# Where a kernel's unread matrix products go during setup and the first units, and who clears the masked blocks

## The diff under test

Unread products of setup go to the second bank of `sc[1]` instead of the next aux bank, so they do not wait for an aux bank. Their first batch before the maxima grows from 6 to 28, and two are put ahead of each later maximum of setup. In units 0 to 2 the fillers are single parts named "keep", which write to the score pair used next; `spread` puts them two by two ahead of later scores and the rest ahead of a values part. Step 0 of unit 0 has a filling aim of its own no longer, and in its steps 0 and 1 two keeps follow each part beside the scores. VectorE clears the diagonal blocks of the first three steps of unit 3 too.

```diff
@@ -80,11 +80,17 @@
 NORM_TILES = [range(0, 4), range(4, 8)] + [range(TPB * b, TPB * b + TPB) for b in range(1, B)]
 PIECES = 13
-SCATTERS = (1, 2)
+CLEAR_FROM, CLEAR_UNTIL = (1, 0), (3, SECOND)
 SCATTER_FROM, SCATTER_STEPS = 9, 20
 VECTOR_NORMS = 3
 BESIDE_M = 3
 ROUTE = 12
+def scatters_in(n, s):
+    return CLEAR_FROM <= (n, s) < CLEAR_UNTIL
 def blocks_of(f):
@@ -136,10 +142,12 @@
     parts += [("qk", 0, j, c) for c in range(2) for j in range(2)]
     parts += [("relay", 0)] + [("fetch", e) for e in range(E)] + [("relay", 1)]
     parts += [("vg", 0), ("stats", 2), ("vg", 1), ("vg", 2), ("stats", 3), ("norm", 2), ("norm", 3)]
-    parts.append(("warm", -1, 0, 6))
+    parts.append(("warm", -1, 0, 28))
     early = maxima()[:EARLY_M]
     for i, x in enumerate(early):
         parts.extend(AHEAD.get(i, []))
+        if i > 0:
+            parts.append(("warm", -1, i, 2))
         parts.extend(with_negations([x]))
         if i + 1 == HALF_M + 1:
             parts.append(("rows", 0, 0))
@@ -221,7 +229,8 @@
         parts.append(("step", n, s))
         only = [x for x in group if x[0] == "max"]
         parts.extend(row_phase(n, s, only[:4]))
-        parts.extend(x for x in group if x not in only[:4])
+        for i, x in enumerate(y for y in group if y not in only[:4]):
+            parts.extend([x] + ([("keep", n, s, 100 + 2 * i + k) for k in range(2)] if n == 0 and s < 2 else []))
         if s == 0 and not f:
             late_values()
         if nf and s in (8, 9):
@@ -281,8 +290,6 @@
 def aim(n, s):
-    if (n, s) == (0, 0):
-        return 0
     return 2900 if n in GROUP_OF else 3300 if n == UNITS - 1 else 4000
@@ -311,9 +318,29 @@
         end = next((j for j in range(i + 1, len(parts)) if parts[j][0] == "step" or parts[j][0] == "hidden"), len(parts))
         n, s = x[1:]
         short = aim(n, s) - sum(array_use(y) for y in parts[i:end])
-        if short > 0:
+        if short > 0 and n < FFN_UNIT[0]:
+            out.extend([("keep", n, s, k) for k in range(-(-short // FILL))])
+        elif short > 0:
             out.append(("warm", n, s, -(-short // FILL)))
-    return out
+    return spread(out)
+def spread(parts):
+    out, held = [], []
+    for x in parts:
+        if x[0] == "keep" and x[3] < 100:
+            held.append(x)
+            continue
+        if x[0] == "scores" and len(held) > 3:
+            out.extend(held[:2])
+            held = held[2:]
+        elif x[0] == "values":
+            out.extend(held)
+            held = []
+        out.append(x)
+    return out + held
 def schedule():
@@ -337,6 +364,7 @@
          "project": "D", "rows_in": "D", "down": "D"}
 AUX = [x for x in SCHED if x[0] in FREES]
 AUXI = {x: i for i, x in enumerate(AUX)}
+NEXT_PAIR = {x: next(y for y in SCHED[i:] if y[0] in ("scores", "hidden")) for i, x in enumerate(SCHED) if x[0] == "keep"}
 NEXT_AUX = {x: next((y for y in SCHED[i:] if y[0] in FREES), None) for i, x in enumerate(SCHED) if x[0] == "warm"}
 D_AFTER = {x: sum(FREES[y[0]] == "D" for y in AUX[:i + 1]) for i, x in enumerate(AUX)}
 A_AFTER = {x: sum(FREES[y[0]] == "A" for y in AUX[:i + 1]) for i, x in enumerate(AUX)}
@@ -349,8 +377,8 @@
 VALS = {x: i for i, x in enumerate(x for x in SCHED if x[0] == "values")}
 EVAC = {x: i for i, x in enumerate(x for x in SCHED if x[0] == "evacuate")}
-SELS = {x: i for i, x in enumerate(x for x in SCHED if x[0] == "scores" and x[2] in DIAG and x[1] not in SCATTERS)}
-CLEARS = {x: i for i, x in enumerate(x for x in SCHED if x[0] == "scores" and x[2] in DIAG and x[1] in SCATTERS)}
+SELS = {x: i for i, x in enumerate(x for x in SCHED if x[0] == "scores" and x[2] in DIAG and not scatters_in(*x[1:3]))}
+CLEARS = {x: i for i, x in enumerate(x for x in SCHED if x[0] == "scores" and x[2] in DIAG and scatters_in(*x[1:3]))}
 TURNS = {x: i for i, x in enumerate(x for x in SCHED if x[0] == "turn")}
 PROJ = {x: i for i, x in enumerate(x for x in SCHED if x[0] == "project")}
 ROWS = {x: i for i, x in enumerate(x for x in SCHED if x[0] == "rows")}
@@ -911,7 +939,7 @@
                     c, pieces = SUB[s]
                     if pieces[0][0] == 0 and ("evacuate", n - 1 + c, 1 - c) in EVAC:
                         pe.wait_ge(ot_evac, EVAC["evacuate", n - 1 + c, 1 - c] + 1)
-                    if s in DIAG and n in SCATTERS:
+                    if s in DIAG and scatters_in(n, s):
                         pe.wait_ge(cleared, both(CLEARS, n, s))
                     elif s in DIAG:
                         pe.wait_ge(sel_done, both(SELS, n, s))
@@ -927,13 +955,20 @@
                 elif what == "warm":
                     unit = NEXT_AUX[part]
-                    if unit:
-                        aux_free(unit)
+                    if part[1] < 0:
                         src = kT[0] if part[2] < 0 else wh
                         if part[2] == -3:
                             pe.wait_ge(zeroed, 1)
                         for _ in range(part[3]):
-                            nc.tensor.matmul(bank(unit)[:, 0:FILL], src[:, 0:P], src[:, 0:FILL], start=True, stop=True)
+                            nc.tensor.matmul(sc[1][:, 1, 0:FILL], src[:, 0:P], src[:, 0:FILL], start=True, stop=True)
+                    elif unit:
+                        aux_free(unit)
+                        for _ in range(part[3]):
+                            nc.tensor.matmul(bank(unit)[:, 0:FILL], wh[:, 0:P], wh[:, 0:FILL], start=True, stop=True)
+                elif what == "keep":
+                    unit = NEXT_PAIR[part]
+                    wait(pe, sc_done, PAIRI[unit] - 1)
+                    nc.tensor.matmul(pair(unit)[:, 0, 0:FILL], wh[:, 0:P], wh[:, 0:FILL], start=True, stop=True)
                 elif what == "turn":
                     n, c = part[1:]
                     pe.wait_ge(ot_evac, EVAC["evacuate", n, c] + 1)
```

## The program it belongs to

```python
xn = _layernorm(x)
wei = jnp.einsum('bhqd,bhkd->bhqk', q, k) * scale     # q, k, v = xn @ w_qkv, 16 heads of 8
wei = jax.nn.softmax(jnp.where(causal, wei, -jnp.inf), axis=-1)
attn = jnp.einsum('bhqk,bhkd->bhqd', wei, v) @ w_proj + b_proj
topk_logits, topk_idx = jax.lax.top_k(xn @ Wg.T, 2)
h = jax.nn.gelu(jnp.einsum('th,ehi->tei', xn, W1) + b1, approximate=False)
o = jnp.einsum('tei,eih->teh', h, W2) + b2            # only the two chosen experts carry weight
out = x + attn + jnp.einsum('te,teh->th', gates, o)
```

## The kernel as it stood

| | before |
|---|---|
| time, median of 3 (range) | 733.61 us (732.32 to 734.78) |
| the profiled execution's own time | 734.71 us |
| its span in the profile | 732.6 us |
| TensorE busy | 657.2 us (90%) |
| VectorE busy | 526.5 us (72%) |
| ScalarE busy | 441.5 us (60%) |
| GpSimd busy | 268.5 us (37%) |
| unread products (line 936) | 173, 47.9 us busy |

### One profiled run, no edit

The page is one execution under the profiler, slowest core; times in us unless marked ns, Lnnn a source line. Parts: engine busy times, 40 slices in busy tenths (PEclk is TensorE's granted clock), DMA queues, the critical chain, the costliest instruction groups (busy, mean ns, idle before and its releaser), DMA issues.

```text
span 732.6 us, 14474 instructions
## 1 busy us (share of the span) xinstructions
PE 657.2 (90%) x4866; PEld 383.8 (52%) x4866; DVE 526.5 (72%) x1797; ACT 441.5 (60%) x656; POOL 268.5 (37%) x431
## 2 busy tenths in 40 slices
PE   6899678889689999899999999899999999999996
PEld 5575334334336655446565655546555555555533
DVE  6758887597836666776777676777777767877775
ACT  5223353555546667767576776767686866776644
POOL 5812146567710433231333233231333232333412
PEclk9655786789958989999999999999999999999979
DMA  6651974134533817344350615345352515240084
GB/s 161 201 106 29 215 192 125 37 97 142 163 87 98 246 51 158 113 124 138 92 155 27 166 67 139 126 110 155 98 152 76 164 49 156 88 111 16 25 220 127
DMA packets 99289, 87.93 MB, mean 120 GB/s; under 512 B 13296, under 2 KB 86704, under 8 KB 99216
## 3 DMA queue, kind: packets, MB, share of 16 engines
q1 hardware_dynamic: 94320, 76.69, 39.7%
q0 software_dynamic: 4544, 9.35, 3.8%
q10 hardware_dynamic: 352, 0.97, 0.5%
HBM read 49.79 MB, written 20.80 MB: 96 GB/s over the span
## 4 chain that ended last, share of the span: by engine, by line
PE 66%; DVE 16%; ACT 9%; issue 5%; DMA 2%; POOL 1%; ACTq 0%; DVEq 0%
PE ov L923 18%; PE aux L886 13%; PE aux L984 10%; DVE junk L1123 5%; ACT probs L791 4%; PE sc L840 3%; PE aux L936 3%; DVE maxes L1121 3%; PE aux L941 3%; PE sc L906 3%; PE sc L841 2%; PE sc L842 2%; ACT L791 1%; ACT hid L803 1%; DMA qT<-mT 1%
## 5 line engine op out<-in xcount | busy, mean ns | idle before, releaser
L791 ACT ACTIVATE probs<-sc 128x1024 f32<-128x1024 f32 (+1 forms) x320 | 286.6, 941 | 174.2 <-PE sc L906 170.4
L1123 DVE CUSTOM_DVE_ANT_0 junk<-aux,cst 128x128 bf16<-128x128 f32 (+3 forms) x512 | 220.2, 486 | 30.2 <-PE aux L886 27.5
L886 PE MATMUL aux<-kT,qT 32*128 32x512 f32 (+3 forms) x768 | 198.2, 444 | 33.8 <-DVE maxes L1123 9.3
L707 POOL TENSOR_SCALAR_AFFINE_SELECT probs<-probs 128x256 f32<-128x256 f32 x224 | 89.0, 411 | 281.9 <-ACT probs L791 276.3
L1121 DVE TENSOR_REDUCE maxes<-aux 128x1 f32<-128x512 f32 x256 | 163.1, 682 | 39.0 <-PE aux L886 35.7
L923 PE MATMUL ov<-probs,v 128*32 128x512 f32 (+3 forms) x1536 | 173.6, 542 | 5.1 <-POOL probs L707 4.9
L886 PEld LDWEIGHTS aux<-kT,qT 32*128 32x128 f32 x768 | 88.8, 196 | 122.3 <-DVE maxes L1123 32.3
L906 PE MATMUL sc<-qT,kT 32*128 32x512 f32 (+3 forms) x768 | 141.8, 425 | 5.6 <-DMA qT<-mT 3.8
L722 POOL DMA_INDIRECT ys<-ysb,back x78 | 75.7, 970 | 103.6 <-DVE ysb L1171 58.7
L984 PEld LDWEIGHTS aux<-w2all,hid 128*128 128x128 f32 x624 | 77.6, 195 | 39.2 <-DVE maxes L1121 23.5
L984 PE MATMUL aux<-w2all,hid 128*128 128x128 f32 x624 | 89.5, 288 | 0.3 <-DVE kql L1060 0.3
(11 more groups left out here) (121 smaller groups left out, 602.8 us busy)
## 6 DMA issues: line engine op xcount, KB each, us to landing
w1b<-w_scr SPq DMA_DIRECT2D x39, 512.0 KB, 4.5
w2all<-in_L_ffn_W SPq DMA_DIRECT2D x39, 256.0 KB, 3.3
xs<-ysb SPq DMA_DIRECT2D x13, 387.0 KB, 8.8
kT<-kqh SPq DMA_DIRECT2D x32, 128.0 KB
w_scr<-w1b SPq DMA_DIRECT2D x8, 512.0 KB, 4.1
qT<-kqh SPq DMA_DIRECT2D x30, 128.0 KB
xrow<-in_L_attn_x SPq DMA_DIRECT2D x7, 512.0 KB, 6.5
xsin<-xs SPq DMA_DIRECT2D x9, 387.0 KB, 3.8
```

The costliest lines, as they stand in the source:

```text
L707: last_ = nc.gpsimd.affine_select(out=block_, in_=block_, compare_op=ALU.is_ge, fill=0.0, base=0, pattern=[[0, 2], [1, P]], channel_multip ...
L791: nc.scalar.activation(probs[:, s % 2, 2 * half:2 * half + 2, 0:cols], pair(part)[:, :, 0:cols], ACT.Exp).then_inc(sc_done, 1)
L886: last_ = nc.tensor.matmul(bank(part)[:, at:at + cols], qT[n % 3][rows, P * i:P * i + P], kT[n % 3][rows, k0:k0 + cols], start=True, stop= ...
L1123: last_ = nc.vector.tensor_tensor_reduce(out=junk[:, AUXI[part] % 3, at:at + cols], in0=src, in1=cmask[:, W - cols:W], scale=1.0, scalar=L ...
```

## Timing with the edit

New time over old: 1.0276, so slower.

The changed kernel took 753.85 us (median of 10, 746.14 to 757.3) against 733.05 us (727.72 to 741.73) for the kernel before in the same comparison. The ratio is 1.0276, with a 95% interval of 1.0222 to 1.0331: about 20 us slower. The profiled execution took 753.32 us, with a span of 751.2 us.

A forecast was written before the change was run, and what follows sets the result against it. It took TensorE to bound setup's maxima at half speed, and the kernel behind unit 3 at a steady clock. 733.6 - 6 (setup) - 4 (start of unit 3) - 2 (units 0 to 2) = 721.6 us; range 709 to 733.

The forecast's parts named there:

- the gain of 2 us for units 0 to 2: Units 0 to 2, VectorE nearly as loaded as TensorE: spread fillers bring 2 us by a steadier clock, net of array time.
- The prediction's way to the slower side: Clock stays low despite fillers: 34 products at 0.36 us, 7 us first batch, 7 us unit 0; about 744 us; slower 0.12.
- Setup: Setup's maxima, 24 to 57 us: 26 us in place of 33 if the clock holds, 7 us less, counted as 6.
- The start of unit 3: Start of unit 3: VectorE clearing takes 6 us of GpSimd's scatters off the path; counted 4, expert rows need the last scatter.

## Afterwards

### Why the prediction missed

The prediction was 722 us. The kernel took 753.85 us, against 733.05 us before.

**The main cause** of the slower time is where the unread products of units 0 to 2 were put: spread among the narrow products of each step (maxima and scores of 32 rows), in place of one batch at its head. The same products were run in both places, in a kernel that leaves out the change's doubled products (the two behind each part in unit 0's first two steps) and keeps all else of it. Spread ahead of scores and values, as in the change, it took 748.3 us (ratio to before 1.019). With one batch at the head of each step it took 732.3 us (0.9996). In their traces the stretch from the first values product to the end of unit 2 was 149.2 and 129.8 us. With the spread products written to another bank, the aux bank that the kernel before used, it was slower still (1.0336). The spread products left the array longer at its lower clock: in unit 2 the array was busy 40.02 us at a granted clock of 0.76 in the changed kernel, against 32.03 us at 0.91 in the kernel before, with nearly the same instructions. That the place costs the time is shown by the runs; that it does so by way of the clock rests on the traces and on the granted clock of the other executions (0.902 to 0.919 spread, 0.923 to 0.937 in batches), which agree.

**The second cause** is the doubled products. Left out, with the fillers still spread, they gave back some 6 of the 20 us (748.3 us, 1.019). In the changed kernel's own trace they weigh as much as the places do: the stretch from unit 0's first maximum to its first values product lost 13.43 us, the rest of units 0 to 2 lost 13.06 us. The doubled products together with batches at the head of the steps were not run, so 14 us for the places and 6 us for the doubling hold for this order of taking them out.

**The step that failed** is the gain of 2 us for units 0 to 2, "spread fillers bring 2 by a steadier clock, net of their array time". I took a filler's worth from its number and not from its neighbours. The old batch stood behind the last values products and transposes, and in the trace the clock came up in that dense stretch, some 4 us after the values block began. The new places put the fillers among maxima and scores of 32 rows, and the clock came up some 8 us after it began and fell again. Measured: from the first values product to the end of unit 2 the change took 13.06 us more, in place of 2 less.

**The same term left out the doubled products' price.** The sum has no term of its own for the 22 products added to unit 0's first two steps. Together with eight fillers, 30 unread products ran there at 0.50 of full speed, and the stretch to the first values product took 25.09 us against 11.66 us. In the kernel before, VectorE was busy 10.30 of those 11.66 us; the products made the array the limit there. The clock fell 0.2 us after unit 0 began in the changed kernel's trace, and up to 6.3 us after in the traces of other kernels with the same setup, so what made it fall is not shown. The prediction's way to the slower side was a clock that stays low in spite of the fillers, and 744 us. It was right in kind for this stretch, where it counted some 7 us, and wrong for setup, where the clock held. Its terms as written (34 products at 0.36 us, 7 and 7 us, less 4) add to about 22 us and so to 756 us, not 744; that this lies near the measured time is luck.

**Setup: right in kind, mis-sized.** I counted 6 us, from a clock that holds most of the time. It held all of the time: the granted clock went from 0.60 and 0.50 to 1.00. But setup ended only 4.34 us sooner. The 34 products put beside the maxima took 10.06 us of array time in place of the 7 counted, and the rest of the array's work 17.5 us in place of 16. With setup's change alone the kernel took 728.5 us (0.9942), about 4 us less than before. "TensorE: Matmul & The Clock Gate" in the Trainium skill, section "What's actually happening", says that the clock is throttled by default and recent activity releases it, at one of two levels. The rise to 1.00 in setup agrees with the activity and the two levels; that the throttled level is the default, no run here shows: from 0 to 5 us, with no product run yet, the granted clock reads 1.00.

**The start of unit 3: the size came out, its cause not.** I counted 4 us for VectorE clearing the blocks in GpSimd's place. The stretch was 5.36 us shorter, and the scatters left the chain of waits. But with the change's setup and the old fillers the stretch took 13.4 us without VectorE clearing there, and 14.1 us with it, both below the 17.3 us of the kernel before. In the changed kernel GpSimd's last scatter began at 213.72 us, ahead of the end of unit 2 at 218.39 us, so a selection behind it would have had little to wait for. The medians of the two runs (728.5 and 724.2 us) favour the clears, but their intervals overlap, and in the traces the whole difference lies in the stretch behind step 0 of unit 4, whose instructions are the same.

**Open** is why the kernel with batches in the score pair (0.9996) stays a per cent above the one with the old fillers in aux banks (0.9899). Seven more products in step 0 of unit 0 and the bank differ between them, and were not tried one at a time; for spread products the score pair was the faster bank (1.019 against 1.0336), which speaks against the bank. Open too is why the kernel without the doubled products lost half of its lead within unit 0. Its clock was low there (53.5 us at 0.60, against 47.2 us at 0.75 in the changed kernel), and so it was with the spread products in the aux bank (53.3 us at 0.66).

### What to carry to other kernels

An unread product that is meant to hold the array's clock has a place as well as a number. Here one batch at the head of a step, behind dense wide work or ahead of a DMA's landing, did better than pairs among narrow products. Read the granted clock of the next few microseconds, not the average. At the lower clock six such products took 2.29 us against 1.31 us, so ask of each what it costs where the clock falls in spite of it. Change setup and the steady units in separate runs; here a gain of half a per cent in the one was hidden under a loss of over three in the other.

### What the runs showed of the hardware

- The array can be busy nearly all the time and stay at the lower level. From 52.49 to 77.58 us it was busy 24.74 of 25.09 us at a granted clock of 0.50. Part of that work were products of 32 rows. In the kernel with batches in the score pair the clock even fell with the array busy: 2.99 of 3 us from 24 to 27 us, and down to 0.53 in the next. The section "HAM oscillation — how this bites in real kernels" of "TensorE: Matmul & The Clock Gate" in the Trainium skill ties the fall to gaps in which the array is idle; here the measurement shows a fall and a low level without such a gap, and it decides.
- Five traces of the same setup, and a sixth with 15 more products at its end, held the upper clock up to unit 0; a seventh lost it at 27 us. The fall cost some 18 us up to unit 0, although the array was busy for all of the time from 25 us on. That execution took 745.8 us, with a median of 732.3 us for its kernel.
- The moment of a fall differs between executions of the same instructions: two kernels with one and the same program up to unit 3 lost the upper clock 0.7 and 3.8 us after unit 0's first maximum.
- The granted clock of 1.00 outlasted waits: from 166 to 168 us in unit 2 with the old fillers the array was busy 1.62 of 2 us and the next window is still at 1.00, while in the changed kernel a window with 0.75 of 2 us busy came just ahead of a fall to 0.50.
